# The first batch's values projected ahead of the unit loop, and the loads and weight splits around it regrouped

**Profiler page.** How to read it: one execution, slowest core, us unless ns; L and a number is a source line. 1 busy time by engine, 2 the same in 40 slices (tenths; PEclk the granted TensorE clock), 3 DMA queues, 4 the chain that set the end, 5 groups by cost and what they waited for, 6 DMA issues and landing times.

```text
span 222.2 us, 4252 instructions; the slowest of 8 cores (216.3 to 222.2 us)
## 1 busy us (share of the span) xinstructions
PE 199.2 (90%) x1574; PEld 134.1 (60%) x1574; DVE 144.4 (65%) x327; ACT 121.9 (55%) x261; POOL 62.6 (28%) x76
## 2 busy tenths in 40 slices
PE   7798949999999898998999999899998999999990
PEld 2563743768544344553487755368767656999870
DVE  3587828666687785888873798976483450257345
ACT  2346254346898789685565655857446488303110
POOL 2066625747666673641000000100000110011003
PEclk9999975579999999999999999999999999999996
DMA  4935973020048155059000000000000001000102
GB/s 103 303 95 156 237 158 112 17 55 3 4 120 248 38 142 143 4 152 182 4 0 3 0 3 3 0 4 1 0 3 1 3 0 50 0 0 4 47 0 94
DMA packets 16088, 13.86 MB, mean 62 GB/s; under 512 B 3666, under 2 KB 14867, under 8 KB 16003
## 3 DMA queue, kind: packets, MB, share of 16 engines
q1 hardware_dynamic: 15588, 12.09, 20.3%
q0 software_dynamic: 480, 1.51, 2.5%
HBM read 6.12 MB, written 1.05 MB: 32 GB/s over the span
## 4 chain that ended last, share of the span: by engine, by line
PE 64%; DVE 15%; DMA 7%; ACT 5%; issue 5%; POOL 1%; SPq 1%; DVEq 0%; ACTq 0%
PE work L1058 27%; PE ps_o L1058 13%; PE ps_m L1058 11%; PE ps_s L1058 11%; DVE mx L798 7%; DMA x<-decT 4%; DMA oT<-wkT 3%; ACT pr L569 3%; PE work L1176 1%; DVE x L875 1%; DVE xraw L926 1%; POOL rstd L523 1%; DVE bn L860 1%; ACT turning L562 1%; PE work L1217 1%
## 5 line engine op out<-in xcount | busy, mean ns | idle before, releaser
L798 DVE TENSOR_REDUCE mx<-ps_m 128x1 f32<-128x512 f32 x128 | 85.8, 686 | 38.3 <-PE ps_m L1058 36.9
L569 ACT ACTIVATE pr<-ps_s 128x512 f32<-128x512 f32 x128 | 74.8, 599 | 42.0 <-PE ps_s L1058 40.7
L1058 PE MATMUL ps_m<-ks,qs 96*128 96x512 bf16 x128 | 52.7, 413 | 4.3 <-DVE mx L798 2.5
L1058 PE MATMUL ps_s<-qs,ks 98*128 98x256 bf16 x256 | 49.9, 278 | 3.7 <-ACT pr L569 3.3
L523 POOL TENSOR_TENSOR rstd<-ve,mhalf 128x1 f32<-128x1 f32 x16 | 8.5, 548 | 112.5 <-DVE ve L870 112.5
L1058 PE MATMUL work<-xt,wqkv 128*128 128x512 f32 (+1 forms) x60 | 28.8, 552 | 4.7 <-ACT vs L562 2.9
L1058 PEld LDWEIGHTS ps_s<-qs,ks 98*128 98x128 bf16 x256 | 17.9, 99 | 24.2 <-ACT pr L569 11.7
L1058 PE MATMUL ps_o<-pr,vs 128*17 128x256 f32 x512 | 30.7, 380 | 0.0
L1058 PEld LDWEIGHTS ps_o<-pr,vs 128*17 128x17 f32 x512 | 13.4, 97 | 14.1 <-issue 4.5
L1058 PEld LDWEIGHTS ps_m<-ks,qs 96*128 96x128 bf16 x128 | 12.9, 101 | 14.1 <-DVE mx L798 9.4
L1058 PEld LDWEIGHTS work<-xt,wqkv 128*128 128x128 f32 x60 | 14.2, 254 | 8.3 <-ACT vs L562 3.1
(11 more groups left out here) (134 smaller groups left out, 249.7 us busy)
## 6 DMA issues: line engine op xcount, KB each, us to landing
ks<-parts SPq DMA_DIRECT2D x22, 128.0 KB, 2.4
qs<-parts SPq DMA_DIRECT2D x12, 128.0 KB, 2.3
qs<-parts SPq DMA_DIRECT2D x21, 64.0 KB, 2.0
xraw<-xT SPq DMA_DIRECT2D x4, 256.0 KB, 6.0
x<-x SPq DMA_DIRECT2D x1, 1024.0 KB, 5.7
out<-x SPq DMA_DIRECT2D x4, 256.0 KB, 2.2
turning<-wup SPq DMA_DIRECT2D x1, 520.0 KB
x<-encT POOLq DMA_DIRECT2D x1, 512.0 KB, 7.2
```

Source lines behind the costliest of these rows:

```text
L569: nc.scalar.activation(pr[:, i % PR_RING, k % 2, 2 * (k // 2):2 * (k // 2) + 2, :], ps_s[:, k % 2, :, :], ACT.Exp, scale=float(HD) ** -0.5 ...
L798: nc.vector.tensor_reduce(mx[:, h // HC, k % 2, h % HC:h % HC + 1], ps_m[:, k % 2, :], AX_X, ALU.max).then_inc(mx_st, 1)
L1058: return nc.tensor.matmul(dst, lhsT, rhs, start=first, stop=last, skip_group_check=True)
```

**Starting point.**

| what | value |
|---|---|
| median of 3 runs (lowest, highest) | 223.65 us (223.43, 226.54) |
| the profiled execution, its time | 224.05 us |
| the profiled execution, span of the slowest core (core 5) | 222.2 us |
| spans of the 8 cores | 216.3 to 222.2 us |
| granted TensorE clock, mean of a core | 0.950 to 0.981 |
| busy: TensorE / VectorE / ScalarE / GpSimd | 199.2 / 144.4 / 121.9 / 62.6 us |
| chain that ended last: TensorE, VectorE, DMA, ScalarE | 64%, 15%, 7%, 5% |
| one row maximum on VectorE (128 of them) | 686 ns |

**Reference program.**

```python
q = (x @ w_q.T).reshape(b, s, H, HD)      # b 16, s 512, E 256, H 16, HD 16
k = (x @ w_k.T).reshape(b, s, H, HD)
v = (x @ w_v.T).reshape(b, s, H, HD)
q = _apply_rope(q, cos, sin)
k = _apply_rope(k, cos, sin)
att = softmax(einsum('bqhd,bkhd->bhqk', q, k) / sqrt(HD))
x = layernorm(x + einsum('bhqk,bkhd->bqhd', att, v).reshape(b, s, H * HD) @ w_o.T)
...
base = x @ W_base + b_base
h = relu(x @ W_enc[n] + b_enc[n])         # for each of N = 8 experts
losses = mean((h @ W_dec[n] + b_dec[n] - x) ** 2)
top1 = argmin(losses over n)
adp = connected_idx[top1]
x = layernorm(x + base + relu(x @ W_down[adp] + b_down[adp]) @ W_up[adp] + b_up[adp])
```

**Patch.** The two value projections of batch 0 move from units 0 and 3 to the prologue, between the fourth query and key projection and the 29 matmuls on zeros; ScalarE empties their banks before its unit loop. The low part of wv is made by GpSimd, between the issues of its two stacks, instead of by VectorE; that of wo goes to GpSimd at unit 16. The parts of projection 3 (second keys) are made and stacked ahead of the loops. Of the five other weights only wv and decT are loaded at the start, from the sync queue; encT, woT and W_base are loaded there after projection 3 is stacked, where encT and decT had been issued by GpSimd. The Gram matrix moves from unit 16 to 12, its reading from 22 to 18, the projections 4 and 5 from units 3 and 6 to 0 and 3, and the high parts of wo, wbase, wenc and wdec to units 14, 15, 16 and 22.

```diff
--- before.py
+++ after.py
@@ -83,11 +83,11 @@
 
 
 
-QK_AT = (-4, -3, -2, -1, 3, 6, 22, 34, 42, 53)
-V_AT = ((3, 0), (25, 26))
-GRAM_AT = 16
-
-GRAM_READ, CONSTS_AT = 22, 44
+QK_AT = (-6, -5, -4, -3, 0, 3, 22, 34, 42, 53)
+V_AT = ((-1, -2), (25, 26))
+GRAM_AT = 12
+
+GRAM_READ, CONSTS_AT = 18, 44
 RESIDUAL_AT = 48
 ADAPTERS_AT = 70
 
@@ -101,8 +101,8 @@
 PIECES = {"qk": 6, "v": 6, "gram": BLOCKS, "encode": 4, "score": 5, "loss": 2, "finish": 2}
 
 
-WEIGHTS_LOW_AT = (24, 41, 27)
-ROPE_AT, WEIGHTS_AT, X_AT = (3, 15, 19), (0, 4, 5), 15
+WEIGHTS_LOW_AT = (16, 24, 41, 27)
+ROPE_AT, WEIGHTS_AT, X_AT = (7, 9), (14, 15, 16, 22), 11
 
 STACK_AT = (22, 33, 39, 50, 58, 67)
 
@@ -320,7 +320,7 @@
         zero_st = sem("zero_st")
         xlo_st = [sem(f"xlo_st{b}") for b in range(B)]
         wlo_st = sem("wlo_st")
-        wvolo_st = sem("wvolo_st")
+        wvlo_st = sem("wvlo_st")
         wbase_st = sem("wbase_st")
 
 
@@ -443,14 +443,17 @@
             load_qk(KEY, 1)
             load_raw(sp, 0, wvT)
             sp.dma_start(idn[:, :], ident).then_inc(idn_in, 16)
-            load_raw(sp, 1, woT)
-            load_raw(sp, 2, W_base)
+            load_raw(sp, 4, decT)
             for m in DVE_ROPE:
                 stack(sp, m, [t for t in ROWS if t not in POOL_ROWS.get(m, ())], stack_in)
 
             for c in range(EC):
                 sp.wait_ge(xlo_st[0], c + 1)
                 load_x(1, c)
+            stack(sp, POOL_ROPE[0], ROWS, stack_in)
+            load_raw(sp, 3, encT)
+            load_raw(sp, 1, woT)
+            load_raw(sp, 2, W_base)
 
             sp.wait_ge(one_st, 1)
             sp.dma_start(ks[STACK:STACK + MROWS, :, :, :].rearrange("p b h s -> p (b h) s"),
@@ -458,7 +461,6 @@
             sp.dma_start(small[:, :], consts).then_inc(const_in, 16)
             sp.dma_start(cidi[:, :], cidx).then_inc(const_in, 16)
             sp.dma_start(wups[R + 1:R + 2, :], b_base).then_inc(const_in, 16)
-            stack(sp, POOL_ROPE[0], ROWS, stack_in)
             for u in range(END):
                 for q in range(QUARTERS):
                     if u == maxima_at(q) + 1:
@@ -470,7 +472,7 @@
                     adapters()
                 if u == RESIDUAL_AT:
 
-                    sp.wait_ge(wlo_st, len(RAW) - 2)
+                    sp.wait_ge(wlo_st, len(RAW) - 1)
                     was_emptied(sp, ("wb",))
                     sp.dma_start(x1[:, :, :, :].rearrange("p b t e -> p (b t) e"),
                                  x.rearrange("b (t p) e -> p (b t) e", p=P)).then_inc(res_in, 16)
@@ -532,20 +534,21 @@
             for k, (w, whole) in enumerate(((wq, wq_raw), (wk, wk_raw))):
                 pool.wait_ge(wqkhi_st, k + 1)
                 low(w[:, LO, :, tok(1)], whole[:, :, tok(1)], w[:, HI, :, tok(1)], wqklo_st)
-            for m, rows in POOL_ROWS.items():
-                stack(pool, m, rows, pool_stack_in)
-            load_raw(pool, 3, encT)
-            load_raw(pool, 4, decT)
-            add_identity()
+            stack(pool, 0, POOL_ROWS[0], pool_stack_in)
+
+            pool.wait_ge(whi_st, 1)
+            low(wv[:, LO], wv_raw, wv[:, HI], wvlo_st)
+            stack(pool, 1, POOL_ROWS[1], pool_stack_in)
             pool.wait_ge(trig_in, 16 * 2)
             rotate(POOL_ROPE[0])
             low_x(1)
+            add_identity()
             for m in POOL_ROPE[1:3]:
                 rotate(m)
             for u in range(END):
                 for k, at in enumerate(WEIGHTS_LOW_AT):
                     if u == at:
-                        low_weight(k + 2)
+                        low_weight(k + 1)
                 for m in POOL_ROPE[3:]:
                     if u == QK_AT[m] + ROTATE:
                         rotate(m)
@@ -689,13 +692,16 @@
             high_part(0)
             middle_part(0)
             high_weight(0)
-            high_weight(1)
             high_part(1)
             middle_part(1)
             high_part(2)
             for piece in range(3):
                 store_qk(3, piece)
             middle_part(2)
+            for j in (1, 0):
+                store_v(0, j)
+            high_part(3)
+            middle_part(3)
             for u in range(END):
                 if 0 <= u // UNITS - LAG < SLOTS:
                     exp(u // UNITS - LAG, u % UNITS)
@@ -704,24 +710,24 @@
                         store_o(g)
                 for b in range(B):
                     for j in range(2):
-                        if u == V_AT[b][j] + PIECES["v"]:
+                        if b and u == V_AT[b][j] + PIECES["v"]:
                             store_v(b, j)
                 if u == GRAM_READ:
                     store_gram()
                     store_wb()
                 if u == X_AT:
                     high_x(1)
-                for m, at in zip(POOL_ROPE, ROPE_AT):
-                    if m in (4, 5) and u == at:
+                for m, at in zip(POOL_ROPE[1:3], ROPE_AT):
+                    if u == at:
                         for piece in range(3):
                             store_qk(m, piece)
-                    if u == at + 3:
+                    if u == at + 7:
                         high_part(m)
-                    if u == at + 5:
+                    if u == at + 9:
                         middle_part(m)
                 for k, at in enumerate(WEIGHTS_AT):
                     if u == at:
-                        high_weight(k + 2)
+                        high_weight(k + 1)
                 for m in POOL_ROPE[3:]:
                     if 0 <= u - QK_AT[m] - QK_READ < 3:
                         store_qk(m, u - QK_AT[m] - QK_READ)
@@ -999,16 +1005,10 @@
             turn(2, 3)
             low_part(1)
             leave(2)
-            for k in range(2):
-                w, whole = RAW[k]
-                dve.wait_ge(whi_st, k + 1)
-                nc.vector.tensor_tensor(w[:, LO], whole, w[:, HI].bitcast(F32),
-                                        ALU.subtract).then_inc(wvolo_st, 1)
+            low_part(2)
             for u in range(END):
                 if u < UNITS * SLOTS:
                     maximum(u // UNITS, u % UNITS)
-                if u == 1:
-                    low_part(2)
                 for q in range(QUARTERS):
                     if u == maxima_at(q):
                         negate(q)
@@ -1155,7 +1155,7 @@
                 step = ("v", b, j)
                 ps = begin(step, piece)
                 if not (b or piece):
-                    pe.wait_ge(wvolo_st, 1)
+                    pe.wait_ge(wvlo_st, 1)
                 if b and not piece:
                     for c in range(EC):
                         pe.wait_ge(xlo_st[b], c + 1)
@@ -1202,7 +1202,7 @@
                 pe.wait_ge(o_st, 4 * (2 * b + j + 1))
                 if not (b or j or t):
 
-                    pe.wait_ge(wlo_st, len(RAW) - 2)
+                    pe.wait_ge(wlo_st, len(RAW) - 1)
                 for g in range(H // GROUP):
                     ins = nc.tensor.transpose(ps[:, tok(g)], oT[:, g, tok(t)], idn[:, :])
                 end(ins, step)
```

**Effect.** The kernel now needs 2.2% more time.

The changed kernel takes 228.28 us (median of 4 runs, 228.01 to 228.78), the kernel before 224.24 us in the same comparison: a ratio of 1.0217 with a 95% interval of 1.018 to 1.0254. It is slower, clear of noise, though the interval leaves open whether by more than 2%; 220.2 us was forecast. The page of the changed kernel shows its slowest core, 7, with a span of 226.2 us; the median of the eight spans went from 218.9 to 224.1 us. Busy time hardly moved (TensorE 199.2 to 200.2 us, VectorE 144.4 to 143.4, ScalarE 121.9 both times), so the time went into waits.

A forecast was written before the change was run, and what follows sets the result against it. The prediction took TensorE's first 24 units to be held by a value bank ScalarE empties late, then a lowered clock. 2.9 us later, 7.8 regained and 1.5 lost gave 3.4 us faster, 220.2 us, range 216.8 to 223.2.

The forecast's parts named there:

- What bounds there: First 24 units: ScalarE waits for encT and decT, empties the value bank late; TensorE stands 2.92 us, then clock 0.50.
- The start: Ahead of unit 0: 24 value matmuls take about 2.7 us, so unit 0 starts near 25.2 us, 2.9 later.
- The baseline: Units 16 and 24 at 39.44 and 48.32 us before; forecast near 36.9 and 43.4, unit 24 4.9 us earlier.
- The sum: Up to unit 24: about 0.72 us a unit; 2.9 us later, 7.8 regained, 1.5 lost, so 3.4 us faster.
- The loss at the Gram bank: Projection 6, unit 22: ScalarE empties the bank behind its high part of projection 5, near 43 us; 1.5 us lost.
- That the gain at unit 24 stays to the end: Behind unit 24: same work and TensorE full, so the 3.4 us gain should stay to the end.
- The way to the other side: First 24 units: clock falls when lightly filled, GpSimd holds ScalarE longer, nothing regained: 226 us; slower by over 2%: 0.06.

**Why the prediction was wrong.**

The prediction said 220.2 us, 3.4 us faster than before, and the kernel became 4.0 us slower. Point by point:

- **What bounds there: half right.** It said that TensorE's list in the first 24 units was held by a PSUM bank that ScalarE empties late, with a halved clock behind it. That held, and it is the very mechanism that made the changed kernel slower, with another bank.
- **The start: right.** It put the start of the units at 25.2 us, and the slowest core showed 25.55, the median of the cores 25.3. The maxima's turning at unit 16 was forecast at 36.9 us and came at 35.95 (median 35.8). Units 0 to 16 do run faster, 10.4 us for 14.6 by the median, but since they start later this brings unit 16 forward by only 0.5 us.
- **The baseline: wrong.** The 4.9 us to be regained by unit 24 were read off the slowest core of one execution, where unit 24 started at 48.1 us (48.3 in the chain). On the other seven cores it started between 42.2 and 45.6 us. Its median was 45.0, against the forecast 44.9 (43.4 and 1.5 for the bank): most of the gain was against an outlier. The metric does follow the slowest core, so such a core counts, but a change gains there only as long as no other core becomes the slowest. The sum also slipped: 0.72 us a unit from 25.2 us gives 42.5 for unit 24, not 43.4.
- **The loss at the Gram bank: mis-sized, and this is the step that failed.** It put unit 24 at 43.4 us without the bank and took 1.5 us for ScalarE's late emptying of it. Measured, unit 24 started at a median of 48.9 us, 5.5 behind the 43.4. The count had ScalarE's high part of projection 5, which stands ahead of the Gram read, near 43 us. It came at 47.38 us and the Gram read at 48.65 on the slowest core, at 45.1 to 48.7 on all. Two things were missing. First, GpSimd adds the identity to W_base ahead of its rotations, and nothing was counted for the landing of W_base: the diff moves its load behind the stacks of projection 3, and GpSimd stood 4.39 us for it on the slowest core. With W_base and the constants loaded early the high part came at 42.1 to 43.5 us, as counted, and unit 24 still only at 46.2 us. So, second, 1.5 us was too little even by its own count: on the slowest core 1.27 us pass from that high part to the Gram read, most of it the high part of wenc (1.04 us), which the change moves from unit 4 to unit 16 and so in between, and 2.28 more pass to unit 24; from 43 us that gives 46.6.
- **A wait that it did not see.** The three small loads of constants were not touched by the diff, but encT and the six stacks of projection 3 were put ahead of them in the sync engine's list, and woT and W_base, ahead of them before too, were moved to just in front of them. TensorE waited for them on seven of eight cores, up to 5.37 us.
- **That the gain at unit 24 stays to the end, as the work behind it is the same: right in kind,** for a loss. The median core is 3.9 us late at unit 24 and 5.1 us late at the end. The further 1.2 us lie behind unit 24, where the clock was lower for longer (0.81 from 50 to 60 us on the slowest core, against 0.97 before; 0.90 for 1.00 on core 4). That the clock is the reason is not shown, as no run took that part by itself.
- **The way to the other side,** the clock falling again and GpSimd's chain holding ScalarE longer than counted, was near to what happened, though the clock fell behind a standstill of TensorE and not in lightly filled units. It was priced at 226 us, and slower by over 2% got a chance of 0.06.

The main cause of the measured outcome is the Gram bank, held by a late load: TensorE fills the bank at units 12 to 15, and in ScalarE's list its reading stands behind the parts of projections 4 and 5, hence behind GpSimd, hence, on seven of eight cores, behind W_base. The late constants are a second hold over the same microseconds. What shows it: with the constants loaded early alone the kernel took 228.19 us (ratio to before 1.0186), and TensorE waited 7.2 us for the Gram read in place of the constants; with W_base early alone it took 227.51 (1.0171); with both 224.68 (1.0049, for 1.0217 of the changed kernel); and with both and the Gram read moved ahead of the parts 221.81 (0.987). The Gram read moved ahead with the loads left late was not run, so how much the bank alone would give back is open. The values in the prologue stayed there all the time, so they are not the cause of what these runs gave back. One more run prices the later start: with both loads early and 12 of the 29 matmuls on zeros taken out, unit 0 started 2.2 us earlier and the kernel took 223.78 us, 0.9 less (1.5 by the ratios), as part of the earlier start is waited away at the same bank.

**What to carry to other kernels.**

A load, a read-out or a wait that is moved in an in-order list moves all that stands behind it: go through each list of the diff and ask of every untouched line behind the edit when it is now reached, the small ones too. When a bank is filled earlier, its reader has to move with it and must stand ahead of waits for slower engines, or the earlier fill only holds the bank longer. And take the baseline of a stretch from all cores: one core's trace can be an outlier by nearly as much as the gain in question (here 3.1 us for 3.4); where two waits cover the same time, take both away in one run, as each alone can show next to nothing.

**What the runs showed of the hardware.**

A small load can land late. b_base is 1 KB and the last of three small loads that TensorE waits for together. In the changed kernel, on the seven cores that waited, the wait ended 3.6 to 7.3 us after b_base was issued; with W_base early and the constants still late, 4.2 to 6.4 us (on core 1 issued at 36.03 us, behind encT and woT of 768 KB, and waited for until 42.46). A stack of 128 KB from on-chip parts took 2.4 us at the median. Traffic alone does not explain it: on core 5 of the changed kernel b_base was issued at 34.12 us and waited for until 41.37, and the DMA engines' mean busy share was 0.17 from 38 to 40 us and 0.02 from 40 to 41.3. Which of the three loads was the late one, and why, stays open.

Issuing is not free either, and its cost scatters: the 32 bytes of cidx took 0.29 to 1.66 us to issue on the eight cores of the changed kernel, 0.37 to 1.85 us in the kernel before, and 0.33 to 0.71 us with the constants early. On core 7 of the changed kernel encT, woT, W_base, the ones and the three constants together kept the sync engine from 31.87 to 38.45 us. The Trainium skill, "DMA: Bandwidth & Descriptors", section "Issuing engines are not separate DMA queues", says that issuing from several engines "will only save the time on the sequencer it takes to initiate the DMA, which is usually small relative to the DMA itself". For W_base on core 7 the trace agrees (0.47 us to issue, 5.24 us until it had landed in the chain); for woT there less so (1.71 of 6.2 us), and W_base took 2.26 us to issue on another core. The three constants took 2.8 us of issues for 20 KB on core 7 (0.45, 1.66 and 0.66 us); when each of them landed no row shows.
